# Local attention blocks: rotary products and squares taken from the projection banks, with new step orders

**Profile.** One profiled execution on the slowest core, in us unless ns is written; L12 is line 12 of the kernel. 1 busy time (PEld: TensorE's weight loads), 2 busy tenths in 40 slices (PEclk: granted clock), 3 DMA queues, 4 the chain that ended last, 5 costly groups with the idle time before them and its releaser, 6 DMA issues. The chain is left out here.

```text
span 620.3 us, 8369 instructions; the slowest of 8 cores (613.9 to 620.3 us)
## 1 busy us (share of the span) xinstructions
PE 531.2 (86%) x2848; PEld 355.3 (57%) x2848; DVE 390.9 (63%) x801; ACT 360.3 (58%) x802; POOL 145.2 (23%) x128
## 2 busy tenths in 40 slices
PE   5889997998679999859897987889879975988897
PEld 2457765676424667335665565667647532555585
DVE  0767466674202557486768766446589989996553
ACT  2578676775446555538666866672864644644232
POOL 0253011110000000031102110224226722673443
PEclk7999999999689999869999998999979976989899
DMA  8820000000025647300000000425355110632453
GB/s 189 275 90 1 1 1 1 2 2 1 1 70 146 166 138 221 144 0 2 2 2 0 1 2 1 106 69 133 76 137 133 37 45 28 136 103 67 107 135 86
DMA packets 31641, 44.25 MB, mean 71 GB/s; under 512 B 2736, under 2 KB 28304, under 8 KB 31344
## 3 DMA queue, kind: packets, MB, share of 16 engines
q1 hardware_dynamic: 31024, 42.78, 25.5%
q10 hardware_dynamic: 576, 0.95, 0.9%
HBM read 37.92 MB, written 5.80 MB: 70 GB/s over the span
## 5 line engine op out<-in xcount | busy, mean ns | idle before, releaser
L611 POOL TENSOR_TENSOR work<-work 128x512 f32<-128x512 f32 x44 | 55.5, 1267 | 108.3 <-DVE work L673 64.7
L595 ACT ACTIVATE work<-psum 128x512 f32<-128x512 f32 (+1 forms) x68 | 39.3, 583 | 68.5 <-PE psum L567 64.8
L567 PE MATMUL psum<-work,w_up 128*128 128x256 f32 x256 | 70.6, 402 | 5.3 <-DVE work L673 4.7
L575 PE MATMUL psum<-work,w_down 128*128 128x256 f32 x256 | 69.0, 394 | 2.8 <-POOL work L611 2.5
L673 DVE SCALAR_TENSOR_TENSOR work<-work,psum 128x512 f32<-128x512 f32 (+1 forms) x68 | 45.0, 666 | 31.4 <-ACT work L595 30.9
L567 PEld LDWEIGHTS psum<-work,w_up 128*128 128x128 f32 x256 | 50.1, 201 | 22.9 <-issue 8.1
L575 PEld LDWEIGHTS psum<-work,w_down 128*128 128x128 f32 x256 | 48.2, 195 | 16.1 <-POOL work L611 7.8
L1441 POOL TENSOR_TENSOR work<-work 128x512 f32<-128x512 f32 x16 | 23.0, 1439 | 135.9 <-DVE work L1398 135.9
L1562 ACT ACTIVATE work<-psum,work 128x192 f32<-128x192 f32 (+1 forms) x128 | 45.3, 402 | 14.6 <-DVE work L1570 14.4
L1359 PE MATMUL psum<-wqkv,xn 128*128 128x512 f32 x96 | 50.5, 637 | 3.0 <-DVE xn L150 1.7
L1543 ACT COPY work<-psum 128x512 f32<-128x512 f32 x64 | 37.5, 586 | 19.9 <-PE psum L1510 9.9
(11 more groups left out here) (213 smaller groups left out, 1108.1 us busy)
## 6 DMA issues: line engine op xcount, KB each, us to landing
work<-expert_weight_rows SPq DMA_DIRECT2D x64, 256.0 KB, 4.2
position_scores<-work SPq DMA_DIRECT2D x8, 640.0 KB, 3.4
work<-position_scores SPq DMA_DIRECT2D x16, 256.0 KB, 4.1
w_up<-in_up_weights SPq DMA_DIRECT2D x1, 2048.0 KB, 12.5
w_down<-in_down_weights SPq DMA_DIRECT2D x1, 2048.0 KB, 17.1
mix<-in_mix_weights SPq DMA_DIRECT2D x2, 789.0 KB, 10.6
qk<-state_readout_rows SPq DMA_DIRECT2D x2, 512.0 KB, 4.8
spare<-state_readout_rows SPq DMA_DIRECT2D x2, 512.0 KB, 4.5
```

Of the source, the lines that this page charges most:

```text
L567: ins = nc.tensor.matmul(up[:, n * SEQ:(n + 1) * SEQ], b.w_up[:, pair * 128:(pair + 1) * 128], self.xn, start=True, stop=True)
L575: ins = nc.tensor.matmul(self.sum, b.w_down[:, q * self.PER_ROUND + n], self.gate_h[q % 3][:, n * SEQ:(n + 1) * SEQ], start=q + n == 0, st ...
L595: nc.scalar.activation(part(self.tanh_h[p % self.TURNS]), part(self.ups[p % self.TURNS]), ACT.Tanh, scale=0.5).then_inc(self.tanh, 1)
L611: return queue.tensor_tensor(h, h, self.weights[load % 2][:, p % self.PER_LOAD], ALU.mult)
```

**Old kernel.**

| | before |
|---|---|
| median of 3 runs | 623.07 us (622.43 to 642.34) |
| the profiled execution's own time | 622.27 us |
| span of its slowest core | 620.3 us |
| spans of the 8 cores | 613.9 to 620.3 us |
| TensorE matmuls busy | 531.2 us (86%) |
| VectorE busy | 390.9 us (63%) |
| ScalarE busy | 360.3 us (58%) |
| GpSimd busy | 145.2 us (23%) |
| mean granted TensorE clock, slowest core | 0.932 |
| first block | 19.5 to 167 us |
| second block, with its neighbours' work | 258 to 406 us |

**Computes.**

```python
def _layer(x, wqkv, qs, ksc, wo, lg, lb, w1, b1, w2, b2):
    h = shift_token(x)
    qkv = h @ wqkv
    q, k, v = jnp.split(qkv, 3, axis=-1)
    q, k, v = (to_heads(q), to_heads(k), to_heads(v))   # 8 heads of 64
    q = l2norm(q) * qs
    k = l2norm(k) * ksc
    q, k = rotary_xpos(q, k)
    o = local_attention(q, k, v)                        # windows of 64, look one back
    x = x + o @ wo
    h = shift_token(x)
    mu = h.mean(-1, keepdims=True)
    var = h.var(-1, keepdims=True)
    h = (h - mu) / jnp.sqrt(var + 1e-05) * lg + lb
    h = h @ w1 + b1
    a, g = jnp.split(h, 2, axis=-1)
    h = a * jax.nn.gelu(g, approximate=False)
    return x + h @ w2 + b2

def rotary_xpos(q, k):
    ...
    q = q * cos * scale + rotate_half(q) * sin * scale
    k = k * cos / scale + rotate_half(k) * sin / scale
```

**Modification.** ScalarE no longer copies q and k to SBUF: it writes their squares to SBUF, directly from the bank, in four instructions of 128x512 a pass where there were four copies and two squares of 128x1024. VectorE's rotary products take q and k from the bank, so the bank is released by the last of the three products and not by a copy. The sum of the squares is a chain of its own (letter R) and follows the products or comes between them; a product waits for the square of its own bank. The strings of both blocks are new. The long strings are shown whole, the rest of the diff is cut.

```diff
@@ -1351,8 +1351,11 @@
             elif self.entered:
                 pe.wait_ge(self.rows_ready, i + 1)
         out = bank(b, 4 + n % 2)
-        if 10 * i + n >= 2:
-            pe.wait_ge(self.evicted, 10 * i + n - 1)
+        before, m = (i, n - 2) if n >= 2 else (i - 1, n + 8)
+        if before >= 0 and m in self.ROTATED:
+            pe.wait_ge((self.split, self.k_split)[m % 3], 2 * before + m // 3 + 1)
+        elif before >= 0:
+            pe.wait_ge(self.evicted, self.evictions(before, m))
         if n < 6:
             t, part = n // 3, n % 3
             at = cols.start + t * 128
@@ -1366,10 +1369,17 @@
                 ins = nc.tensor.transpose(out[:, j * 128:(j + 1) * 128], self.cosine[t][:, at:at + 128], b.ident[:])
             ins.then_inc(self.projected, 1)
 
+    ROTATED = (0, 1, 3, 4)
+    EVICTED = (2, 5, 6, 7, 8, 9)
+
+    def evictions(self, i, n):
+
+        return len(self.EVICTED) * i + self.EVICTED.index(n) + 1
+
     def project_scalar(self, act, i, n):
         s, b = self.nc.scalar, self.b
         odd = i % 2
-        raw, tile = self.raw, 2 * i
+        tile = 2 * i
         src = bank(b, 4 + n % 2)
         act.wait_ge(self.projected, 10 * i + n + 1)
         if n < 6:
@@ -1378,12 +1388,8 @@
                 s.copy(self.v_sb[odd][:, t], src).then_inc(self.evicted, 1)
             else:
                 if part == 0 and i >= 1:
-                    act.wait_ge(self.q_rotated, tile - 1 + t)
-                    act.wait_ge(self.k_rotated, tile - 1 + t)
-                s.copy(raw[t][:, part * INNER:(part + 1) * INNER], src).then_inc(self.evicted, 1)
-            if part == 1:
-                act.wait_ge(self.evicted, 10 * i + n + 1)
-                s.activation(self.sine[t], raw[t], ACT.Square).then_inc(self.squared, 1)
+                    act.wait_ge(self.summed, tile - 1 + t)
+                s.activation(self.raw[t][:, part * INNER:(part + 1) * INNER], src, ACT.Square).then_inc(self.squared, 1)
         else:
             dst, t = (self.k_t, self.q_t)[n % 2][odd], n // 2 - 3
             s.copy(dst[:, :, t * 128:(t + 1) * 128], src.rearrange("p (j n) -> p j n", j=4)).then_inc(self.evicted, 1)
@@ -1391,7 +1397,8 @@
     def rotary(self, l, t, k):
 
         v, b = self.nc.vector, self.b
-        r8, c8, s8 = (x[t][:, k * INNER:(k + 1) * INNER].rearrange("p (h d) -> p h d", d=LD) for x in (self.raw, self.cosine, self.sine))
+        r8 = bank(b, 4 + (3 * t + k) % 2).rearrange("p (h d) -> p h d", d=LD)
+        c8, s8 = (x[t][:, k * INNER:(k + 1) * INNER].rearrange("p (h d) -> p h d", d=LD) for x in (self.cosine, self.sine))
         table = lambda n, x0, x1: b.rope_w[:, l, n, t, x0:x1].unsqueeze(1).broadcast_to([128, LH, x1 - x0])
         v.tensor_tensor(c8, r8, table(2 * k, 0, LD), ALU.mult)
         v.tensor_tensor(s8[:, :, 0:32], r8[:, :, 32:64], table(2 * k + 1, 0, 32), ALU.mult)
@@ -1405,27 +1412,30 @@
         act.wait_ge(self.log_lens, tile + 1)
         self.nc.scalar.activation(lens, lens, ACT.Exp, scale=-0.5).then_inc(self.inv_norm, 1)
 
+    def lengths(self, dve, i, t):
+        v, tile, lens = self.nc.vector, 2 * i + t, self.lens[t]
+        dve.wait_ge(self.squared, 2 * tile + 2)
+        if i >= 1:
+
+            dve.wait_ge(self.q_rotated, tile - 1)
+            dve.wait_ge(self.k_rotated, tile - 1)
+        v.tensor_reduce(lens, self.raw[t].rearrange("p (h d) -> p h d", d=LD), AX, ALU.add).then_inc(self.summed, 1)
+        dve.wait_ge(self.summed, tile + 1)
+        v.tensor_scalar(lens, lens, 1e-24, None, ALU.max).then_inc(self.clipped, 1)
+
     def project_vector(self, dve, i, step):
         v = self.nc.vector
-        l, t = i // GROUP_SEQS, step // 4
+        l, t = i // GROUP_SEQS, step // 3
         tile, lens = 2 * i + t, self.lens[t]
         keys = self.cosine[t][:, INNER:2 * INNER]
-        if step % 4 == 0:
-            dve.wait_ge(self.squared, tile + 1)
+        if step % 3 == 0:
             if i >= 1:
 
-                dve.wait_ge(self.q_rotated, tile - 1)
-            v.tensor_reduce(lens, self.sine[t].rearrange("p (h d) -> p h d", d=LD), AX, ALU.add).then_inc(self.summed, 1)
-            dve.wait_ge(self.summed, tile + 1)
-            v.tensor_scalar(lens, lens, 1e-24, None, ALU.max).then_inc(self.clipped, 1)
-        elif step % 4 == 1:
-            if i >= 1:
-
                 dve.wait_ge(self.projected, 10 * (i - 1) + 8 + 2 * t)
-
-            dve.wait_ge(self.summed, tile + 1)
+            dve.wait_ge(self.squared, 2 * tile + 1)
             self.rotary(l, t, 0).then_inc(self.split, 1)
-        elif step % 4 == 2:
+        elif step % 3 == 1:
+            dve.wait_ge(self.squared, 2 * tile + 2)
             self.rotary(l, t, 1).then_inc(self.k_split, 1)
             dve.wait_ge(self.k_split, tile + 1)
             v.tensor_tensor(keys, keys, self.sine[t][:, INNER:2 * INNER], ALU.add).then_inc(self.k_added, 1)
@@ -1451,7 +1461,7 @@
         keys = SEQ - n if t else 0
         if m < 4:
 
-            pe.wait_ge(self.evicted, 10 * i + (10 if t else 8))
+            pe.wait_ge(self.evicted, self.evictions(i, 9 if t else 7))
         if 6 * i + m >= 2:
             pe.wait_ge(self.exped, 6 * i + m)
         mask = b.mask_bf[:, 0:128] if t == 0 else b.mask_bf[:, 128:320]
...
@@ -1738,8 +1748,8 @@
 
     def vector(self, dve):
         none, groups = (None, ()), range(self.GROUPS)
-        chains = self.chains((self.project_vector, range(8)), (self.maxima, groups), none, none, (self.mix_vector, (2, 4, 5, 6, 7, 8)),
-                             totals=groups, heads=range(4))
+        chains = self.chains((self.project_vector, range(6)), (self.maxima, groups), none, none, (self.mix_vector, (2, 4, 5, 6, 7, 8)),
+                             totals=groups, heads=range(4), lengths=range(2))
         self.in_order(self.orders["vector"], dve, chains, self.beside.vector)
...
@@ -1777,16 +1787,16 @@
 
 
 FIRST_ORDER = {
-    "tensor": "PPPPPPGGGPPGGSGPPTPPSPTPTGTPSPTVGPPGTSTGTGTVPPVTSMTMTMVSMTMMMVTPPGTPGGPGTPVPMPPMSMMMTMTMPPGPPSPTVPSPGTPTPGPTGVTSTVPPMTSMTMTVMTMMSTMTTVTVMMMMMMM",
-    "scalar": "PPPPPGNPGGGPPGNSGPPSPTPTSPTPSTPGNTPSSPPTGNTGSTGSTPPGTSSTMMTMTMMSSPTPTGGPGPGTNPPPPMNMSSMMTMPTPPPSSPGPTPNTSGTPPGTSPTNGTSPPSTMSTMSTMMTMSTSTTTMMMMM",
-    "vector": "PPPPPGPPSPSHSSPPPSPSPPHGSGHSPPUHUSSHMMUSHGMUMMMSUPPUHPHPPMPSSMPPMGMGMHMGSSGPPSPPGPPSHPHSPHSUMSSUHUMHMMMSUSUUHMHMMGMMMM",
-    "gpsimd": "PPGPGGGPPGPGPGGGPG",
+    "tensor": "PPPPPGGPGPPGSPGPGPPTSTPVTGPPTSTGPGPTGPGTSVTVPTPMTSMMTSMTMMMVTPPGGPPTGPGTVPPTPVSMPPMMTSMMTMMTGPPTGSVPPTPGTGPPTPVSTVPPMTSMTMTVMMTMSTMTVTTVMMMMMMM",
+    "scalar": "PPPNPPGGPPPNGGPSPGGPSTPTSPSTNPGTPTSGSPGPTPGGNTSTPSTPTMSSMTMMMTSPPTGGPSPNGTPTGPPPTNSSMPPMTMMTMSTPPSNTGPSPTGPGTSPPPNTGTSPPSTMSTMSTMTMMSTSTTTMMMMM",
+    "vector": "PPGRGPPPRPSSPHSSPRPGPSGPGSRHHSSPUHMGSSUHMGUSMSGMMMHUUPPRUPPHPRHSPSMMHMSMMMSPRPGSHPSPPRHSPHSUMSUGHSUMHMMUSSMUUHMHMMMMMM",
+    "gpsimd": "PPGGPGGPGPGPGGGPPG",
 }
 SECOND_ORDER = {
-    "tensor": "PPPPPPPPSPPTPPSTPPTSTPTPVPVTPTSTVMTPPMTMSTMMMVTMSTPPPTPTVTVPPMPPMMSMMTMMPPPPSTPPTSTPVPTTVPTTPVSMPTPMMTSMMSTMTMTGGVGGTTVTGVGMGMMGGMGMMM",
-    "scalar": "PPPPNPPPNPSPSPPTPTSSTPPTPNTPSSPTPTTNSSTPMPMTSMMTMSTTSPSPTPTTPPNPPPMMSNMMMTPPSPPTSSTPPTSPNTSTPPTPTNSSTPMPMTSSMMTMTSGSGTGGTGTTGGMMGGMGMM",
-    "vector": "PPPPPPPSPSHSSPPSSPPHPHPPHSPSMUUHSMUMMMSMSUSHUUPHPHPPMPPSMPMSMPMMHSSPPSSPHPPPHPHSPSMMSSUUUGHMMMSMSUUUGHHGGGHGMGMGGMGMMM",
-    "gpsimd": "GPGPGGPPGPPPPGGGGG",
+    "tensor": "PPPPPPPPSPPPPTSTTPSTPTPVPTPPTVSTVPPMTSMTMVTMMSMTMTPTPVTPTVPMPMMPPPMMPMSMPTPPSTTPSPTPTVPTPPTVSTVPPMTSMTMTMMSMTMTGGTVGGVTTVGMGMMGGMMGMGM",
+    "scalar": "PPPNPPPPPNPSPPSTPTSSTPTNPSPTSPTPPTNTSPPSTMTMSSMTMMTSTSPTPTNTPPPMMPPNMMPPMSPSPTPTSSTPNPTSPTSPTPPTNTSPSPTMTMSSMMTMTSTGSGTGTTGGGMMGGMMGGM",
+    "vector": "PRPPPPRPSSPHSSRPSSPPPHRHPSHSMUUSSHMUMUSMMSMHGUUPHRPHPPMPRMPMMMSSMHPSSPRSPPSPHHRPSSHMUSUHSMUMUSMMSMUUGHHGGGHMGMGMGGMGMM",
+    "gpsimd": "GPGGGPPPPPPGPGGGGG",
 }
 
...
-        beside.guest.banks_free = (ffn.evicted, 10 * ffn.PASSES)
+        beside.guest.banks_free = (ffn.evicted, ffn.evictions(ffn.PASSES - 1, 9))
```

More of the change, by code:

```diff
@@ L1698, in mix_vector, with chains @@
                 v.scalar_tensor_tensor(out=b.x[:, cols], in0=y, scalar=0.5, in1=b.x[:, cols], op0=ALU.mult, op1=ALU.add).then_inc(self.x_ready, 1)
-    def chains(self, projects, scores, turns, values, mixes, norms=(), totals=(), heads=()):
+    def chains(self, projects, scores, turns, values, mixes, norms=(), totals=(), heads=(), lengths=()):
         passes = range(self.PASSES)
@@ L1704, in chains @@
         return {"P": steps(*projects), "S": steps(*scores), "T": steps(*turns), "V": steps(*values), "M": steps(*mixes),
-                "N": steps(self.inverse_norms, norms), "U": ((self.totals, i, m) for i in passes if i % 2 in self.TOTALLED for m in totals), "H": steps(self.finish_heads, heads)}
+                "N": steps(self.inverse_norms, norms), "U": ((self.totals, i, m) for i in passes if i % 2 in self.TOTALLED for m in totals), "H": steps(self.finish_heads, heads), "R": steps(self.lengths, lengths)}
```

**After the run.** The edit saved 1.6% of the run time.

| | before | after |
|---|---|---|
| median | 623.46 us (4 runs) | 612.82 us (4 runs, 611.50 to 614.66) |
| ratio to before, 95% interval | | 0.9836 [0.9806, 0.9866] |
| the profiled execution's own time | 622.27 us | 613.51 us |
| span of its slowest core | 620.3 us | 611.7 us |
| TensorE / VectorE busy | 531.2 / 390.9 us | 528.8 / 381.6 us |

A forecast was written before the change was run, and what follows sets the result against it. The prediction took a mixture as the local blocks' limit, with TensorE nearly full in the first; a quarter of 23 us freed on ScalarE and VectorE gave 6 us off 623.1 us, so 617 us, 80% range 609 to 625 us.

The forecast's parts named there:

- ScalarE's 17.0 us less: Both local blocks: 32 bank copies become squares at the same cost and 16 squares of 128x1024 at 1.06 us disappear.
- VectorE's stall, taken as 5.9 us: VectorE's half-width products beside GpSimd's add: 32 x 0.18 us are stall, of which a PSUM source may remove part.
- its twin: The other half-width product line on VectorE, averaging 470 ns against 653 ns; the difference was taken as stall.
- 58 us of added bank hold: Projection banks held through three products, 1.8 us longer, 32 times; most of it should lie under other interleaved chains.
- The fear that a quarter of the hold would be exposed: Two projection banks become the gate, TensorE idles: about 9 us of loss, near 632 us; slower by over 2% 0.04.
- a quarter of 23 us reaches the end: Of 23 us taken from engines not setting the pace, about 2 us gained in first block, 4 us in second.
- the rotation starts sooner: Passes in the local blocks start rotation sooner by ScalarE's shorter chain, without square of 1.06 us or length sum; no separate size.

**Why the prediction was right, and what was mis-sized.**

**The main cause of the 10.3 us.** The change shortens the path from a projected bank to the rotated q and k. A product now waits for one square of 0.61 us where it waited for two copies, a square of 1.06 us and a sum of 1.22 us: in the second block's entry the first product starts 2.7 us after the first projection, where it was 6.5 us. It also runs without GpSimd's interference. Two runs show that the gain hangs on this path: the changed kernel with a second square of 0.6 us ahead of every bank's products took 1.0003 of the time before, all of the gain gone, while about the same work on ScalarE behind the squares left the median core within about 1 us of the changed kernel and the slowest within about 4 us; and the changed kernel with the products' source back in SBUF took 1.0061, with products of 66.8 us instead of 48.4. The second square also delays the bank's release, and how much of its cost is that stays open.

**The direction and the range held**: 617 us was forecast, 609 to 625, and 612.8 was measured, within the 2% that was given the greatest chance.

**ScalarE's 17.0 us less.** Measured: 35.8 us to 19.5 us, 16.3 us less; the copy and the square of a bank cost nearly the same (596 and 611 ns). This was well sized, but as a load it was worth little: 16.7 us of such work put back beside the path cost the median core about 1 us, and the slowest core about 4 us in two runs.

**VectorE's stall, taken as 5.9 us of which a part may go.** It was 10 us by the three groups of products together, 58.4 us before and 48.4 us after, and it all went. The forecast compared one half-width product (653 ns) with its twin (470 ns), but the twin was stalled too, as its 414 ns in the changed kernel show, and so was the full-width product (704 and 684 ns). With GpSimd's add left out of the kernel before, 8 us of the stall went, and that was worth 0.5% of the time.

**58 us of added bank hold, mostly hidden.** The hold was 48 us, as the products no longer stall, and TensorE's idle time ahead of the projections rose from 3.0 to 7.8 us. The fear that a quarter of the hold would be exposed, 632 us, did not come true: 5.6 us of idle time are put down to the products.

**The step that missed in size is the last, that a quarter of 23 us reaches the end, 2 us in the first block and 4 us in the second.** Measured were 4.1 and 5.5 us, 9.6 in all by the medians of the cores, and 10.3 us in the metric. The gain was 1.7 times the forecast one, and it is the width of the range, 16 us, that took this in. The forecast weighed load, as a share of what idle engines give back; what counted was delay ahead of a wait. That the rotation starts sooner was named in the forecast, but without a size, and it stood in no term of the sum; it is 3.8 us at the second block's entry. The first block looked full by TensorE's busy time, 121.6 of 131.5 us, and still gave 4.1 us, 3.6 of them in its first pass: an average over the block says nothing of its entry. The clock has no part in this block's gain: the granted clock over it was 0.95 to 0.99 on the eight cores before and 0.96 to 0.98 after.

**TensorE's clock was not in the sum.** In the second block's entry TensorE was idle for 5.0 us, and in and behind this idle time half its clock was granted for 13.7 us on core 7; in the changed kernel it was 3.4 us. Over the 24 us that begin 5.8 us after each core's first projection, all eight cores of the changed kernel had 0.93, where seven had had 0.72 and one 0.86. What that is worth is seen within one kernel, the one with the squares done twice, where some cores fell to the lower level and some did not. Windows of the second block's entry to the end of its first pass, core 0 and then core 7, the same instructions (start:end, length, busy time of TensorE, its weight loads, VectorE, ScalarE and GpSimd, the granted clock, and the DMA share and GB/s):

```profile
248.60:312.40 63.80, 53.41 (x322) 32.09 (x321) 38.82 (x80) 42.32 (x107) 11.12 (x10) 0.87 0.04 12
```

```profile
246.00:305.60 59.60, 48.30 (x322) 29.61 (x320) 38.91 (x80) 42.24 (x107) 11.12 (x10) 0.97 0.03 8
```

With a granted clock of 0.87 the stretch took 63.8 us, with 0.97 it took 59.6 us. Of the eight cores of that kernel, the five with 0.93 over the 24 us took 59.6 to 59.9 us and the three with 0.72 to 0.79 took 62.2 to 63.8 us. So of the 4.4 us that the entry gained, some 2 to 4 us may be the clock's answer to the shorter idle stretch. That is an estimate from these cores, and a rough one: in the kernel before, the core with 0.86 took 61.9 us and those with 0.72 took 62.0 to 63.2 us. The changed kernel with the clock held was not tried. The Trainium skill, "TensorE: Matmul & The Clock Gate", Part 1, states that the array runs at 1.2 GHz when idle and at 2.4 GHz when busy; the trace agrees for the kernel before, with 0.50 granted from within the idle 5.0 us on and 1.00 later. In the changed kernel 0.50 was granted for 3.4 us of which TensorE's matmuls were busy for 2.99 us, behind idle times of 0.65 and 1.63 us, so there a short idle time went with the lower level as well.

**The strings were changed with the data flow.** The old data flow under the new strings took 1.0396 of the time before, VectorE idle for 36.3 us until ScalarE's square. They are an order for the short path only. How much the short path would give under the old order stays open, as in the first block those strings don't fit its waits: TensorE's sixth projection would wait for products that stand behind a step which TensorE does only after it. Whether a third order would make the old data flow faster was not tried either.

**What to carry to other kernels.**

Where engines hand tiles on through semaphores, count the delay between a result and its first use before counting the load that a change takes off: 17 to 19 us of ScalarE's work cost about 1 us of the median core beside the path and 9 to 10 us ahead of it (about 4 and 10 us of the slowest core). A VectorE instruction with both inputs in SBUF that runs beside GpSimd can take 1.49 us instead of 0.42 us, and reading one input from PSUM avoids it; weigh against that how long the bank is then held. When data flow and the order of steps are changed together, test the order on the old flow as well, since alone it can cost time, here 4%.

**What the runs showed of the hardware.**

The stall looks like a wait for the rest of the other instruction and not like a shared bandwidth: in the kernel before, a half-width product of 0.42 us that started at 26.57 us, inside a GpSimd add from 26.13 to 27.77 us, ended at 28.06 us, 0.29 us after the add, and all seven half-width products that an add stalled ended 0.28 to 0.29 us after it. The add lost time too, 1.64 us where it takes 1.27 us in the changed kernel. Half-width products with one input in PSUM averaged 414 ns, while VectorE's adds with both inputs in SBUF (693 ns at the median) still averaged 765 ns in the changed kernel. The changed kernel's products read the bank only after ScalarE's square has ended, though both only read; the Trainium skill, "PSUM — Partial Sum Buffer", section "PSUM bank collisions raise a hardware error", states that ScalarE and VectorE reads of one bank must not overlap. No run here shows that.

Cores running the same instructions differed by up to 4.2 us in one stretch, with a granted clock of 0.87 against 0.97 as the difference that the records show; since the metric is the slowest core, an idle gap that puts only some cores on the lower clock can cost the whole chip.
